# Inverses of row sums: taken before the transpose, read back one DMA per head, and a new order of the work

## The edit

Each item's sums are inverted in place, `TB` x heads columns on 128 partitions, by a new VectorE stage (`r` in the plan); the transpose then turns the inverses, and the former reciprocal on the transposed rows is a copy. The read back is one DMA per head of a 128-row group, for both feature chunks at once, with the head's `d` partitions as outermost dimension; it was one DMA per feature chunk, with the heads outermost. `PLAN` is a new order throughout, with other choices of `t` or `u` and of `+` or `*`.

```diff
+        def rep_count(i):
+
+            return 16 * sum(P // HEAD[ITEMS[n][0]] for n in range(i % 2, i + 1, 2))
...
                     if i >= 2:
-                        sp.wait_ge(s_inv_rep[i % 2], 32 * (i // 2))
+                        sp.wait_ge(s_inv_rep[i % 2], rep_count(i - 2))
...
-                    for c in range(CU):
-                        rows_of = bounce[i % 2, c * per:(c + 1) * per].unsqueeze(1).to_broadcast([per, d, S])
-                        sp.dma_start(inv_rep[:, i % 2, c, :], rows_of).then_inc(s_inv_rep[i % 2], 16)
+                    rows_of = bounce[i % 2, 0:HU[ITEMS[i][0]]].rearrange("(c h) q -> h c q", c=CU)
+                    for h in range(per):
+                        sp.dma_start(inv_rep[h * d:(h + 1) * d, i % 2, :, :],
+                                     rows_of[h].partition_broadcast(d)).then_inc(s_inv_rep[i % 2], 16)
...
-                    pe.wait_ge(s_exp, TB * G0[i + 1])
+                    pe.wait_ge(s_inv, i + 1)
...
-                    dve.reciprocal(inv_row[turned_rows(i), :], bank[turned_rows(i), 0:P]).then_inc(s_job_done, 1)
+                    dve.tensor_copy(inv_row[turned_rows(i), :], bank[turned_rows(i), 0:P]).then_inc(s_job_done, 1)
...
-                dve.wait_ge(s_inv_rep[i % 2], 32 * (i // 2 + 1))
+                dve.wait_ge(s_inv_rep[i % 2], rep_count(i))
...
+            def invert_sums(i):
+                dve.wait_ge(s_exp, TB * G0[i + 1])
+                dve.reciprocal(sums_view(i), sums_view(i)).then_inc(s_inv, 1)
...
-s13 e12 q4b e13 nv2 rep2 u12 p2.0 p2.1
-s14 wo0.1 out1 +v3 q5a
-s15 e14 q5b t13 wo1.0 e15 wo1.1 v4a m2 e16 u14 v4b nv3
-s16 e17
-s17 k5a t15 out2 k5b u16
-s18 +wo2 p3.0 p3.1 rep3 k6a k6b
...
+s13 k4b m1 e12 e13 q4a t11 q4b r2 u12
+s14
+s15 p2.0 e14 p2.1 nv2 +wo1 wo0.1 q5a q5b v4a e15 u13 r3 v4b nv3 out1
+s16 u14 e16 u15 wo1.0 wo1.1 e17 k5a
+s17 k5b u16 e18
+s18 k6a
...
```

More of the change, by code:

```diff
@@ L103 @@
-s16 e17
-s17 k5a t15 out2 k5b u16
-s18 +wo2 p3.0 p3.1 rep3 k6a k6b
[L106 to L172, removed]
-s86 wo13.1 t83 ln2.stats
-s87 ln2.center v15a ln2.rsqrt t84 v15b
-s88
-s89 e87 nv14 rep14 +w1.3 t85 ln2.scale e88 t86 p14.0 u87 e89
@@ L177 @@
[L177 to L188, removed]
-y6 ffn1.0 ffn1.1
-y7 ln4.stats ln4.center h8a h8b h9a ln4.rsqrt h9b h10a
-y8 h10b ln4.scale h11a h11b h12a h12b h13a
@@ L192 @@
[L192 to L195, removed]
-y13
-y14
-y15 ln5.scale res.ffn1
++cT0 k0a *k0 f0 *q0 *xT0 k0b *v0 f1 sumsq0 f2 q0a q0b v0a *xT1 v0b f3 *cT1 e0
+s0
+s1 q1a e1 q1b rms0 sumsq1 k1a k1b
+s2 +k1 t0
+s3 t1 e2 v1a v1b p0.0 r0 rms1 e3 +v1
+s4 nv0
+s5 u2 k2a u3 e4 e5 +q1 rep0 k2b k3a
+s6 e6
+s7 +k2 p0.1 u4 k3b q2a r1 q2b e7 *k3 t5 v2a v2b *v2
+s8
+s9 nv1 +wo0 t6 rep1 m0 e8 u7 out0 q3a +q3 q3b v3a t8 v3b e9 +v3 p1.0 e10 p1.1
+s10 u9 e11
+s11 wo0.0 k4a *q2 t10
+s12
@@ new lines @@
+s13 k4b m1 e12 e13 q4a t11 q4b r2 u12
[4 more added lines that the diff above has]
+s18 k6a
+s19 r4 m2 k6b v5a p3.0 rep2 e19 +wo2 p3.1 rep3
+s20 out2 u17 v5b wo2.0 e20 u18
+s21 u19 nv4 e21 q6a m3 q6b wo2.1 out3 t20 rep4 e22 u21 +k4 e23
+s22 p4.0
+s23 p4.1 r5 wo3.0 +wo3 wo3.1 m4
+s24 t22 nv5 out4 *q4 v6a v6b u23
+s25 e24 *cT2.0 t24 wo4.0 p5.0 p5.1
+s26 wo4.1 e25
+s27 m5 e26 t25 e27 k7a k7b q7a out5 q7b u26 e28 v7a rep5
@@ new lines @@
+s28 +v4
+s29 v7b wo5.0 e29 wo5.1 r6 +q5 p6.0 sa0.0 sa0.1 u27 e30 u28 e31
+s30
+s31 nv6 rep6 q8a q8b t29 r7 k8a mask.sa0 k8b +k5 m6 u30 v8a p6.1 p7.0 out6 u31 v8b wo6.0
+s32 wo6.1
+s33 nv7 rep7 *v5 p7.1
+s34 e32 k9a u32
+s35 e33 k9b +wo4 e34 q9a q9b e35 t33 m7
+s36 v9a out7 e36 t34
+s37 v9b t35
+s38 wo7.0 e37 u36 e38
+s39 wo7.1
+s40 e39 t37 p8.0 r8 nv8 e40
+s41 u38 sa1.0 sa1.1 e41
+s42 t39 rep8 t40 q10a
+s43 e42 m8 +wo5 q10b p8.1
+s44 out8 k10a e43 k10b e44 t41
+s45 t42 wo8.0 u43 e45
+s46 e46 t44 wo8.1 e47
@@ new lines @@
+s47 u45 mask.sa1 p9.0 r9
+s48 t46 u47
+s49 e48 nv9 rep9 v10a
+s50 e49 *k6 res.sa0 e50 v10b *v6 q11a q11b
+s51 +q6 m9 t48 res.sa1 out9 p9.1 k11a k11b u49 e51 +q7 t50
+s52 e52 wo9.0
+s53 wo9.1 t51 e53
+s54 e54 ln0.stats t52 v11a ln0.center t53 e55
+s55 v11b
+s56 r10 t54 k12a ln0.rsqrt e56 res.ca0
+s57 ln0.scale k12b e57
+s58 t55 nv10 p10.0 u56 e58
+s59 ca0.0 u57 ca0.1 rep10 p10.1
+s60 e59 *k7 t58 q12a *v7 e60 m10 t59
+s61 q12b v12a out10
+s62 v12b u60 e61
+s63 u61 e62 e63 mask.ca0 wo10.0 wo10.1 p11.0 r11 t62 t63 nv11
@@ new lines @@
+s64
+s65 e64 e65 rep11 k13a k13b u64 q13a
+s66
+s67 +wo6 u65 e66 m11 e67 q13b out11 p11.1
+s68 +cT2.1 v13a v13b
+s69 wo11.0 e68 wo11.1 e69 t66 ln1.stats
+s70 ln1.center t67 ln1.rsqrt k14a t68 e70
+s71 t69 e71 p12.0
+s72 r12 ln1.scale e72 k14b nv12
+s73 t70 t71 t72 ca1.0 ca1.1 e73 rep12 +w1.0 e74 p12.1
+s74 q14a
+s75 u73 u74
+s76 e75 m12 q14b
+s77 u75 v14a e76 out12
+s78 e77 t76 v14b
+s79 u77 mask.ca1 r13 wo12.0
+s80 u78 p13.0 nv13 e78
+s81 e79 u79 rep13 q15a e80
+s82 +wo7 e81 +w2.0 u80 q15b e82
@@ new lines @@
+s83 m13 +w2.1 p13.1 e83 wo12.1 k15a
+s84 res.ca1 out13 k15b u81 e84 wo13.0 t82
+s85 e85
+s86 wo13.1 t83 ln2.stats
+s87 e86 t84 ln2.center r14 ln2.rsqrt t85 v15a
+s88 v15b
+s89 nv14 rep14 e87 +w1.1 ln2.scale e88 t86 e89 t87 +w1.2 p14.0 u88
+s90 ffn0.0 e90
+s91 res.ffn0 ffn0.1 u89 p14.1 +w2.2
+s92 e91 e92 u90 h0a
+s93 t91 m14 out14 h0b u92 p15.0
+s94 wo14.0 e93 t93 +w2.7 e94 h1a e95 +w1.3
+s95 h1b h2a u94 h2b r15
+y0 nv15 t95 wo14.1 rep15 *w2.4 +w2.3 m15 +w1.4 p15.1 out15
+y1 h3a +w1.6 h3b
+y2 wo15.0 +w1.5 +w1.7 wo15.1 h4a +w2.5 h4b +w2.6
@@ L199 @@
+y3 ln3.stats ln3.center h5a ln3.rsqrt h5b
+y4
+y5 h6a h6b h7a ln3.scale h7b
+y6 ffn1.0 ffn1.1
+y7 h8a ln4.stats h8b ln4.center h9a h9b h10a h10b
+y8
+y9 h11a ln4.rsqrt h11b ln4.scale h12a h12b
+y10 h13a
+y11 h13b h14a h14b
+y12 h15a h15b ln5.stats
+y13
+y14 ln5.center ln5.rsqrt ln5.scale
+y15 res.ffn1
 """
@@ L231, in entry @@
         return ("scale", int(n))
+    if kind == "r":
+        return ("inverse", int(n))
     if kind == "mask":
@@ L443, in decoder @@
         s_exp = sem("s_exp")
+        s_inv = sem("s_inv")
         s_bounce = [sem(f"s_bounce{n}") for n in range(2)]
@@ L1329, in _ @@
                     scale_output(e[1])
+                elif e[0] == "inverse":
+                    invert_sums(e[1])
                 elif e[0] == "out":
```

## The computation

```python
def _mha(q_in, kv_in, mask, wq, bq, wk, bk, wv, bv, wo, bo):
    ...
    scores = jnp.einsum('bhqd,bhkd->bhqk', q, k) / jnp.sqrt(jnp.asarray(D_K, q.dtype))
    scores = jnp.where(mask == 0, jnp.asarray(-1000000000.0, scores.dtype), scores)
    attn = jax.nn.softmax(scores, axis=-1)
    out = jnp.einsum('bhqk,bhkd->bhqd', attn, v)
    out = out.transpose(0, 2, 1, 3).reshape(B, Sq, D_MODEL)
    return _linear(out, wo, bo)
...
t2 = _mha(tgt, tgt, tgt_mask, ...)
x = _layernorm(tgt + t2, ln1_g, ln1_b)
t2 = _mha(x, enc_output, src_mask, ...)
x = _layernorm(x + t2, ln2_g, ln2_b)
t2 = _linear(jax.nn.relu(_linear(x, ffn_w1, ffn_b1)), ffn_w2, ffn_b2)
return _layernorm(x + t2, ln3_g, ln3_b)
```

## The kernel as it stood

| what | value |
|---|---|
| time, median of 3 runs | 463.04 us (461.69 to 464.27) |
| the profiled execution's own time, and its span | 462.44 us, 460.7 us |
| spans of the 8 cores | 451.5 to 460.7 us |
| granted TensorE clock of the profiled core, mean | 0.958 |
| TensorE busy | 419.0 us, 91% |
| VectorE busy | 288.4 us, 63% |
| ScalarE busy | 245.9 us, 53% |
| GpSimd busy | 132.3 us, 29% |
| VectorE `RECIPROCAL` of `inv_row`, 16 of them | 15.2 us, mean 953 ns |
| VectorE idle before the scaling, until the read of `inv_rep` | 32.5 us in 13 waits |
| issues of `inv_rep<-bounce` | 32, 128 KB each, median 538 ns to issue |

### Its profile

The page is one execution under the profiler, slowest core; times in us unless marked ns, Lnnn a source line. Parts: engine busy times, 40 slices in busy tenths (PEclk is TensorE's granted clock), DMA queues, the critical chain, the costliest instruction groups (busy, mean ns, idle before and its releaser), DMA issues. The chain is left out here.

```text
span 460.7 us, 8793 instructions; the slowest of 8 cores (451.5 to 460.7 us)
## 1 busy us (share of the span) xinstructions
PE 419.0 (91%) x3142; PEld 368.0 (80%) x3142; DVE 288.4 (63%) x644; ACT 245.9 (53%) x652; POOL 132.3 (29%) x155
## 2 busy tenths in 40 slices
PE   8899799997986997999967899879889999999994
PEld 8899798985866886987956788768767968999884
DVE  1797438665473627678659896888797726363116
ACT  4676454454425435588546657746877835234240
POOL 3554242220120502144207020850454226424000
PEclk9999899998898998999979899989998999999999
DMA  7842542260220425365653173726474342001001
GB/s 219 286 138 66 187 98 65 69 208 23 68 97 19 138 67 164 101 166 142 165 129 87 57 183 105 203 71 138 162 206 150 109 156 91 2 1 39 8 0 47
DMA packets 22587, 51.03 MB, mean 111 GB/s; under 512 B 2896, under 2 KB 8208, under 8 KB 22544
## 3 DMA queue, kind: packets, MB, share of 16 engines
q1 hardware_dynamic: 22544, 50.46, 38.1%
HBM read 36.72 MB, written 1.15 MB: 82 GB/s over the span
## 5 line engine op out<-in xcount | busy, mean ns | idle before, releaser
L994 ACT ACTIVATE probs<-scores,small 128x256 f32<-128x256 f32 x192 | 95.0, 506 | 68.8 <-DVE small L1201 35.7
L298 PE MATMUL job<-region,ring 128*128 128x256 f32 x960 | 127.0, 286 | 1.7 <-DVE region L1055 1.4
L1065 POOL TENSOR_TENSOR ring<-stage,ring 128x1024 fp32r<-128x1024 f32 (+1 forms) x29 | 68.9, 2381 | 199.3 <-ACT ring L935 199.0
L298 PEld LDWEIGHTS job<-region,ring 128*128 128x128 f32 x960 | 119.3, 191 | 4.9 <-issue 1.7
L860 PE MATMUL probsT<-narrow,probs 128*128 128x128 f32 x384 | 60.6, 287 | 7.2 <-DVE pT L1220 4.3
L860 PEld LDWEIGHTS probsT<-narrow,probs 128*128 128x128 f32 x384 | 46.8, 148 | 14.3 <-issue 6.0
L298 PE MATMUL job<-ring,oT_hi 128*128 128x512 f32 x128 | 44.9, 434 | 14.1 <-issue 5.8
L1207 DVE CUSTOM_DVE_ANT_0 scores<-scores,mask_add 128x256 f32<-128x256 f32 x128 | 51.1, 446 | 4.1 <-PE scores L849 4.0
L298 PE MATMUL job<-ring,region 128*128 128x256 f32 x384 | 51.6, 286 | 0.0
L298 PEld LDWEIGHTS job<-ring,region 128*128 128x128 f32 x384 | 47.8, 191 | 0.6 <-issue 0.4
L935 ACT ACTIVATE ring<-stage 128x1024 fp32r<-128x1024 f32 (+1 forms) x39 | 40.2, 1042 | 5.6 <-PE job L298 3.1
(11 more groups left out here) (119 smaller groups left out, 581.7 us busy)
## 6 DMA issues: line engine op xcount, KB each, us to landing
stage<-in_w SPq DMA_DIRECT2D x47, 512.0 KB, 4.1
pack<-nat SPq DMA_DIRECT2D x96, 128.0 KB, 2.4
inv_rep<-bounce SPq DMA_DIRECT2D x32, 128.0 KB
rows_sb<-in_rows SPq DMA_DIRECT2D x3, 768.0 KB, 4.8
stage<-in_acts SPq DMA_DIRECT2D x4, 512.0 KB, 4.3
rows_sb<-in_acts SPq DMA_DIRECT2D x2, 512.0 KB, 10.8
x<-in_x SPq DMA_DIRECT2D x2, 512.0 KB, 11.3
out<-x SPq DMA_DIRECT2D x3, 256.0 KB, 2.0
```

Source lines behind the costliest of these rows:

```text
L298: mm = pe.matmul(out, lhs[a], rhs[b], start=first and n == 0, stop=last and n == 2)
L994: act.activation(probs[:, g % 3, t, :], scores_ps[g % 2][:, t * S:(t + 1) * S], ACT.Exp, bias=neg_max[:, g % 2, t:t + 1], scale=rstd[:, b, ...
L1065: ins = eng.tensor_tensor(lo[:, rest], raw[:, rest], hi[:, rest], ALU.subtract)
```

## On the chip

Change in run time: -7.1%.

| kernel | time, median | ratio to the kernel before, 95% |
|---|---|---|
| before, in the same runs | 463.65 us | |
| changed | 430.42 us | 0.9292 (0.9246 to 0.9337) |

The change takes 33 us off, 7.1%, and the forecast of 452 us (443 to 461) missed it by 22 us.

What follows compares the result with a forecast made beforehand. TensorE, busy 91% of the span, was taken as the bound; three gaps with clock loss (about 6, 5 and half of 6 us) gave 14 us, less 3 for new gaps: 463 - 11 = 452 us, range 443 to 461.

Steps and rivals of the forecast that it cites:

- the mechanism: Read of repeated inverses in L0: two of 16 DMA engines busy; partitions outermost takes the pair from 8.8 to 3-4 us.
- that term: Slow reads of the inverses before the scaling: TensorE gaps won back with their clock loss, 14 us in all.
- three gaps of TensorE: TensorE idle gaps of 3.7, 3.1 and 3.7 us, costing about 6, 5 and 6 us with their clock loss.
- the third: TensorE gap of 3.7 us booked as issue, in a stretch crowded with transfers; half of about 6 us counted.
- gaps that the new order would open: TensorE gaps opened elsewhere by the new order; 3 us taken off the gain.
- the reciprocal: On the path to scaling: 0.95 us becomes a 0.2 us copy and tiny reciprocal; some 10 us less VectorE, mostly off path.

## Review

### Why the prediction was wrong

**The main cause.** The kernel got 33 us faster chiefly because the reads of the repeated inverses were spread over the DMA engines. With these reads alone changed, order and reciprocal as before, the kernel took 437.05 us against 464.64 us, which is 27.6 of the 33 us. With them changed in the first layer only, where the number of DMAs and their bytes stay the same, it took 444.49 and 445.44 us against 463.61 us; what differs there is the shape of the transfer, with 64 partitions and no longer 2 heads as its outermost dimension. The new order and the early inverse, taken together, brought the rest: from 437.05 to 430.42 us.

**Right: the mechanism.** The prediction read the DMA share of 0.12 during a read as two busy engines of 16, and expected the spread to take the read from 8.8 us to 3 or 4. In the old order the same read then took 4.0 us to the scaling, at shares up to 0.64, and the TensorE gap of 3.7 us behind it was gone with its half clock. The Trainium skill has this as a rule ("DMA: Bandwidth & Descriptors", section "Rules for kernel authors"): an outermost dimension of a size under 16 "confines the whole DMA to at most c engines". The trace agrees: the share was 0.12 with two heads outermost, and 0.25 with four (kernel before, a read in SA, from 280 to 282 us).

**Wrong: the size of that term.** The prediction priced the slow reads by three gaps of TensorE, of 3.7, 3.1 and 3.7 us. With their clock loss, and with the third counted by half, they came to 14 us, 11 in the first layer and 3 later. The reads were worth 27.6 us: about 18.5 in the first layer and 8 in the two later ones. VectorE idled 32.5 us in 13 waits for these reads, and whatever did not show as one of the three gaps was put at nothing, without a reason.

Between the kernel before and the one with only the reads changed, TensorE's idle time fell by 15.2 us (41.7 to 26.5) and its busy time by 10.9 us (419.0 to 408.1). The three gaps give 9.3 us of the 15.2: the first two went, and the third, of which only half was counted, fell from 3.7 to 1.2 us. In SA and CA the reads that VectorE waited for in both kernels took 4.9 to 8.1 us from issue to scaling before, and 3.6 to 5.1 us after. Another 5.1 us lay in two gaps of the first layer that the sum left out. Both are booked to ScalarE's `probs`, since a list of waits names only the last releaser.

One of them goes through VectorE. Held at the scaling, it takes the maxima of the next heads late; ScalarE's exps come late; and TensorE waits for ScalarE. In the timeline and the windows of the kernel before:

```profile
109.44 0.69 DVE L1215 TENSOR_TENSOR o_sum<-out,inv_rep 128x512 f32<-128x512 f32 x1 [3.60 <-DMA inv_rep<-bounce]
...
110.95 0.56 ACT L994 ACTIVATE probs<-scores,small 128x256 f32<-128x256 f32 x1 [6.50 <-DVE small L1201]
...
111.75 1.14 PE L860 MATMUL probsT<-narrow,probs 128*128 128x128 f32 x4 [2.60 <-ACT probs L994]
```

```profile
109.40:111.80 2.40, 0.04 (x1) 0.08 (x2) 2.30 (x6) 0.85 (x3) 0.00 (x0) 0.84 0.00 0
111.80:117.00 5.20, 5.20 (x27) 3.32 (x28) 3.40 (x5) 3.89 (x10) 0.00 (x0) 0.50 0.01 2
```

A read stands at the head of this chain. The gap cost 2.4 us of standing and half of the next 5.2 us, which ran at clock 0.50 (1.2 GHz), 5 us in all.

The other goes through a weight transfer. ScalarE waited for it, its exps came late, and TensorE waited for these (timeline, then the DMA issues from 36 to 46 us, in the kernel before):

```profile
50.79 1.06 ACT L935 ACTIVATE ring<-stage 128x1024 fp32r<-128x1024 f32 x1 [2.49 <-DMA stage<-in_w]
...
53.08 1.65 PE L827 MATMUL scores<-pack 64*128 64x256 f32 x12 [2.54 <-ACT probs L994]
```

```profile
stage<-in_w SPq DMA_DIRECT2D x2, 512.0 KB, 7.6
```

With the reads alone changed, the two weight transfers at this place took not 7.6 but 4.5 us to land, and neither wait is there:

```profile
stage<-in_w SPq DMA_DIRECT2D x2, 512.0 KB, 4.5
```

They ran beside the slow read (issued at 38.52 us, used at 49.29 us), which is the likely cause of their delay; no run isolated it.

The clock made the gaps dearer by more than half: with the reads alone, 15.2 us of idle time went and 10.9 us of busy time with it; over the whole change, 19.4 and 12.3 us.

**Wrong in sign: the new order.** The prediction took off 3 us for gaps that the new order would open. The order and the early inversion together brought 6.6 us instead (437.05 to 430.42 us). They do so only together. With the new reads in all of these kernels:

| | reciprocal after the transpose | inverse before it |
|---|---|---|
| old order | 437.05 us | 457.22 us directly ahead of the transpose; 438.67 us placed ahead |
| new order | 438.55 us | 430.42 us |

With the old reads the new order alone took 460.02 us, 4.6 us less than before, and with them VectorE still waited 44.6 us for the reads.

**Near in size, missed in its effect: the reciprocal.** The prediction expected a reciprocal of 0.95 us to become a copy of 0.2 us and a tiny reciprocal, some 10 us less of VectorE, mostly off the path. In the changed kernel (VectorE's groups: busy us, mean ns, idle before):

```profile
L1150 DVE COPY inv_row<-job 8x128 f32<-8x128 f32 (+1 forms) x16 | 4.6, 286 | 2.5 <-PE job L707 2.2
...
L1227 DVE RECIPROCAL narrow<-narrow 128x8 f32<-128x8 f32 (+1 forms) x16 | 3.6, 222 | 8.7 <-ACT probs L1002 8.6
```

The copy took 0.29 us and the reciprocal 0.22 us; together they are 8.2 us for 15.2, so 7 us less. What the prediction did not see is that the new form makes TensorE's transpose wait for one more engine. Put directly ahead of the transpose in the old order, this handover cost 28.5 us of waits and 20 us of time; with a few stages of lead the waits were 1.5 us and 18.5 us came back. Even so the old order gained nothing from it (438.67 against 437.05 us).

**Open.** 8 us separate the old order with lead from the changed kernel. In the old order the scaling of the first layer norm on VectorE runs beside two GpSimd instructions, takes 5.5 us and not 1.4, and TensorE then stands for 4.3 us. The new order avoids that. With the clock loss behind it this could be most of the 8 us, but it is only argued: the new order with the old reciprocal avoided it as well and took 438.55 us. Why that order pays only with the early inverse was not settled.

### What to carry to other kernels

Give a broadcast read its partitions as outermost dimension, and check by the DMA share during it: here a share of two sixteenths while a consumer waited was worth 18.5 us in one layer, though a read was only 256 KB. When you price a wait on an engine that is not the bottleneck, follow the late work through every engine to the bottleneck's gaps, whatever releaser these are booked to, look at the other transfers that run beside a slow one, and add the stretch at half clock behind each gap. When work moves ahead of a handover to another engine, the consumer inherits the producer's queue: give it lead in the order, or an instruction of 0.2 us can cost more than the one of 0.95 us that it replaces, as it did here.

### What the runs showed of the hardware

- Two DMAs of 128 KB whose outermost dimension had 2 entries kept a share of 0.12 of the 16 engines, and the pair took 8.8 us from issue to use. With 64 entries, the same bytes and the same number of DMAs, it took 4.0 us. With 4 entries the share was 0.25 and the pair took 4.9 us.
- The time of `RECIPROCAL` followed the elements in a partition and not the number of partitions: 128 elements on 8 or 16 partitions took 953 and 954 ns at the mean, 8 elements on 128 partitions 198 ns and 16 elements 247 ns.
- A pair of VectorE `SCALAR_TENSOR_TENSOR`, each with two inputs in SBUF, was held by GpSimd: it took 1.41 us alone and 5.38 to 5.68 us beside two GpSimd `TENSOR_TENSOR`, the second of which took 2.79 us where it took 2.39 us alone. The Trainium skill ("Trainium Architecture — The Big Picture", section "What this means for kernel authors") calls the port pair that VectorE and GpSimd share "an exclusive lock (not a bandwidth split)". The trace fits it: in the old order with the inversions placed ahead, the first GpSimd instruction began at 226.45 us and the pair at 226.59 us, the second GpSimd instruction ended at 231.57 us and the pair 0.6 us later, and one instruction of the pair takes 0.7 us alone.
- Behind four TensorE gaps of the kernel before, of 2.5 to 3.7 us (they end at 53.1, 111.7, 146.7 and 235.4 us), the granted clock was 0.50 (1.2 GHz) over the next 3.0 to 5.2 us, in which TensorE was busy nearly from end to end.
